# Causal attention: the next tile's scores go ahead of the turned output, the mask is laid into PSUM by matmul, and the tiles are written out

**Trace summary.** How to read it: one execution, slowest core, us unless ns; L and a number is a source line. 1 busy time by engine, 2 the same in 40 slices (tenths; PEclk the granted TensorE clock), 3 DMA queues, 4 the chain that set the end, 5 groups by cost and what they waited for, 6 DMA issues and landing times.

```text
span 1580.5 us, 32680 instructions
## 1 busy us (share of the span) xinstructions
PE 1398.2 (88%) x13476; PEld 990.6 (63%) x13476; DVE 906.1 (57%) x1902; ACT 712.5 (45%) x1175; POOL 270.9 (17%) x256
## 2 busy tenths in 40 slices
PE   6987766999999999999999999986765639999998
PEld 3665554565666666666666666664433328889887
DVE  2446775556476777677767776764566662223222
ACT  2331221333366666666666666652222233334331
POOL 0001220000101010100000000001111045455552
PEclk9998886999999999999999999997878759999999
DMA  7782000100000000000000000005223101111100
GB/s 265 309 312 56 0 0 1 42 0 0 22 23 23 23 23 23 22 23 22 21 9 21 19 22 23 2 2 105 42 40 53 27 26 54 41 40 40 43 37 28
DMA packets 101152, 74.36 MB, mean 47 GB/s; under 512 B 75444, under 2 KB 96692, under 8 KB 98740
## 3 DMA queue, kind: packets, MB, share of 16 engines
q1 hardware_dynamic: 99780, 72.05, 15.4%
q10 hardware_dynamic: 1264, 0.72, 0.2%
HBM read 66.99 MB, written 5.77 MB: 46 GB/s over the span
## 4 chain that ended last, share of the span: by engine, by line
PE 61%; issue 31%; DVE 3%; POOL 2%; ACT 2%; POOLq 0%; DVEq 0%; ACTq 0%
PE psS L1945 11%; PE psA L1725 8%; PE psS L1712 7%; PE psC L1739 6%; PE psD L1673 5%; PE psD L1680 5%; PE psB L1725 4%; PE psB L1667 2%; PE psB L1957 2%; PE psA L1957 1%; PE psC L1957 1%; PE psD L1957 1%; PE psB L1451 1%; PE psD L1451 1%; ACT arena L794 1%
## 5 line engine op out<-in xcount | busy, mean ns | idle before, releaser
L1174 DVE TENSOR_SCALAR_CACHE_REDUCE arena<-psS 128x1604 f32<-128x1604 f32 x128 | 234.1, 1829 | 160.3 <-PE psS L1712 160.3
L787 ACT ACTIVATE arena<-arena,least 128x1604 f32<-128x1604 f32 x128 | 209.0, 1633 | 29.3 <-DVE arena L1174 29.3
L1725 PEld LDWEIGHTS psA<-ident,arena 128*128 128x128 f32 x1024 | 114.6, 141 | 98.3 <-issue 68.6
L1725 PE MATMUL psA<-ident,arena 128*128 128x128 f32 x1024 | 162.6, 281 | 6.6 <-ACT arena L794 5.8
L1394 DVE TENSOR_TENSOR region<-region,psS 128x512 f32<-128x512 f32 x64 | 44.1, 688 | 146.3 <-POOL hid_low L613 95.4
L794 ACT ACTIVATE arena<-psA 128x512 f32<-128x512 f32 x128 | 76.5, 597 | 108.4 <-PE psA L1725 108.4
L1712 PE MATMUL psS<-relbuf,region 32*128 32x400 f32 (+1 forms) x1024 | 122.1, 546 | 0.6 <-ACT relbuf L775 0.6
L1739 PE MATMUL psC<-arena 128*32 128x128 f32 (+1 forms) x3328 | 115.5, 275 | 1.0 <-DVE cT L1198 1.0
L1725 PE MATMUL psB<-ident,arena 128*128 128x128 f32 (+1 forms) x640 | 112.6, 274 | 0.0
L1945 PE MATMUL psS<-x_high,w_high 128*128 128x512 f32 x256 | 100.9, 394 | 12.9 <-DVEq L1386 12.9
L1673 PE MATMUL psD<-region,x_wk 128*32 128x401 f32 x984 | 105.5, 500 | 0.8 <-DVE arena L1168 0.7
(11 more groups left out here) (320 smaller groups left out, 2712.6 us busy)
## 6 DMA issues: line engine op xcount, KB each, us to landing
arena<-in_ctx SPq DMA_DIRECT2D x8, 1664.0 KB, 7.1
arena<-in_ctxT SPq DMA_DIRECT2D x8, 1601.0 KB, 10.3
region<-in_ctxT SPq DMA_DIRECT2D x16, 600.0 KB, 4.0
region<-in_L_ffn_w12T SPq DMA_DIRECT2D x16, 512.0 KB, 4.2
rel_scratch<-relbuf SPq DMA_DIRECT2D x18, 256.0 KB, 3.6
region<-in_L_ffn_w3T SPq DMA_DIRECT2D x8, 512.0 KB, 5.8
relbuf<-rel_scratch SPq DMA_DIRECT2D x64, 64.0 KB, 2.5
region<-in_ctxT SPq DMA_DIRECT2D x16, 200.5 KB, 2.4
```

The lines of the kernel that those rows point to most:

```text
L787: act.activation(p4[p % 2], p4[p % 2], ACT.Exp, bias=least4[:, p % 2:p % 2 + 1], scale=-1.0, accum_out=total4[:, j, p:p + 1]).then_inc(sem ...
L1174: ts(p4[p % 2].rearrange("p (r k) -> p r k", r=QTR), psS[:, :].rearrange("p (r k) -> p r k", r=QTR)[:, :, 0:WQ], -1.0, None, ALU.mult, ALU ...
L1725: ins = pe.transpose((psA, psB)[g % 2][0:KEYS4[k], i_ * P:(i_ + 1) * P], p4[p % 2][:, k * P:k * P + KEYS4[k]], ident[:])
```

**Timings so far.**

| | before |
|---|---|
| time, median of three runs | 1581.32 us (1581.23 to 1582.61) |
| profiled execution: time / span | 1582.3 us / 1580.5 us |
| mean granted clock of TensorE | 0.934 of full |
| TensorE matmul busy | 1398.2 us (88%) |
| VectorE busy | 906.1 us (57%) |
| ScalarE busy | 712.5 us (45%) |
| GpSimd busy | 270.9 us (17%) |

**Task.**

```python
def _L0_attn_ref(x, wq_sem, wk_sem, wq_geo, wk_geo, wv, wo, k_sem_null, k_geo_null, v_null):
    ...
    ks_full = jnp.concatenate([ksn, ks], axis=2)
    kg_full = jnp.concatenate([kgn, kg], axis=2)
    v_full = jnp.concatenate([vn, v], axis=2)
    scores = jnp.einsum('bhqd,bhkd->bhqk', qs, ks_full).astype(jnp.float32) * sem_scale + jnp.einsum('bhqd,bhkd->bhqk', qg, kg_full).astype(jnp.float32) * geo_scale
    causal = jnp.tril(jnp.ones((t, t), dtype=bool))
    mask = jnp.concatenate([jnp.ones((t, 1), dtype=bool), causal], axis=1)
    scores = jnp.where(mask[None, None], scores, NEG)
    probs = jax.nn.softmax(scores, axis=-1).astype(v.dtype)
    out = jnp.einsum('bhqk,bhkd->bhqd', probs, v_full)
    out = out.transpose(0, 2, 1, 3).reshape(b, t, H * v_hd)
    return out @ wo
    ...
x = x + _L0_attn_ref(_layernorm(x, axis=-1), ...)
```

**Change tried.** On TensorE the scores of tile t + 1 are issued after the weighted values of tile t and ahead of the transposes of its output; those of tile 0 go ahead of the first tile. The causal mask no longer goes through VectorE: for each tile two matmuls of the identity with the mask (repeated over eight heads by a stride of zero) open the accumulation in the two score banks, as soon as the scores of the tile ahead have been read, and the score matmuls add to it. VectorE reads the masked scores from PSUM, for the maximum and for the subtraction. The loops over the tiles of TensorE, VectorE and ScalarE are written out in the program; GpSimd's loop stays.

```diff
--- before.py
+++ after.py
@@ -737,7 +737,7 @@
             act.wait_ge(sem("g_set"), 2)
             copy_norm(N2, twice=True, ps=psS)
             values(0, first=True)
-            with act.Fori(0, TILES - 1) as t:
+            for t in range(TILES - 1):
                 tile(t, True)
             tile(TILES - 1, False)
 
@@ -1023,10 +1023,10 @@
                     norm(t + 1, t + (N2 + 1))
                 dve.wait_ge(sem("a2_scores"), t + 1)
                 nul = psS[:, 1536:1536 + H]
-                ch(tt(w["s"], psS[:, 512:1536].rearrange("p (h k) -> p h k", k=LQ), bc(causal[:], 1, H), ALU.add))
-                ch(dve.tensor_reduce(mx[:, 0:H], w["s"], AX.X, ALU.max))
+                score = psS[:, 512:1536].rearrange("p (h k) -> p h k", k=LQ)
+                ch(dve.tensor_reduce(mx[:, 0:H], score, AX.X, ALU.max))
                 ch(tt(mx[:, 0:H], mx[:, 0:H], nul, ALU.max))
-                ch(tt(w["s"], w["s"], bc(mx[:, 0:H], 2, LQ), ALU.subtract))
+                tt(w["s"], score, bc(mx[:, 0:H], 2, LQ), ALU.subtract)
                 tt(w["nul"], nul, mx[:, 0:H], ALU.subtract).then_inc(sem("a2_s"), 1)
                 if before is not None:
                     result(before)
@@ -1047,7 +1047,7 @@
             norm(0, N2)
             queries_keys(0)
             tile(0, None, True)
-            with dve.Fori(1, TILES - 1) as t:
+            for t in range(1, TILES - 1):
                 tile(t, t - 1, True)
             tile(TILES - 1, TILES - 2, False)
             result(TILES - 1)
@@ -1577,7 +1577,14 @@
                     ins = project(ps2[n // 2][:, n % 2 * D:(n % 2 + 1) * D], a2_w[:, n])
                 ins.then_inc(sem("a2_proj"), 1)
 
-            def tile(t, before, more):
+            def mask(t):
+
+                for c in range(KC):
+                    mm(psS[:, 512 * (c + 1):512 * (c + 2)], ident[:], bc(causal[:], 1, HH), start=True, stop=False,
+                       skip_group_check=True)
+
+            def content(t):
+
                 pe.wait_ge(sem("a2_q"), t + 1)
                 pe.wait_ge(sem("a2_kbdG"), t + 1)
                 pe.wait_ge(sem("a2_kbdV"), t + 1)
@@ -1587,8 +1594,11 @@
                     for j in range(NJ):
                         r = slice(j * LQ, (j + 1) * LQ)
                         ins = mm(psS[r, 512 * (c + 1):512 * (c + 2)], qT[:, c, j, :],
-                                 work2["kbd"][:, j, c].rearrange("p h k -> p (h k)"), start=True, stop=True)
+                                 work2["kbd"][:, j, c].rearrange("p h k -> p (h k)"), start=False, stop=True,
+                                 skip_group_check=True)
                 ins.then_inc(sem("a2_scores"), 1)
+
+            def tile(t, before, more):
                 if more:
                     pe.wait_ge(sem("a2_vbd"), t + 1)
                     turn_norm(t + (N2 + 1), psS)
@@ -1598,18 +1608,26 @@
                     projected(t + 1)
                 if before is not None:
                     pe.wait_ge(sem("a2_done"), t)
+                if more:
+                    pe.wait_ge(sem("a2_s"), t + 1)
+                    mask(t + 1)
                 attn_turned(work2, "a2", t, (psC, psD))
                 if more:
                     values_of(psS[:, 0:512], a2_wv, t + 1).then_inc(sem("a2_v"), 1)
                 attn_weighted(work2, "a2", t, psC)
+                if more:
+                    content(t + 1)
                 attn_turned_out("a2", t)
 
             pe.wait_ge(sem("ld_w2"), 8 * 16)
             turn_norm(N2, psS)
             projected(0)
             values_of(psS[:, 0:512], a2_wv, 0).then_inc(sem("a2_v"), 1)
+            pe.wait_ge(sem("ld_const"), 7 * 16)
+            mask(0)
+            content(0)
             tile(0, None, True)
-            with pe.Fori(1, TILES - 1) as t:
+            for t in range(1, TILES - 1):
                 tile(t, t - 1, True)
             tile(TILES - 1, TILES - 2, False)
             attn_result("a2", TILES - 1, a2_wo)
```

**Predicted.** A chain across engines bounds each causal-attention round: 15.8 us, with 0.2 allowed, against 18.16. Seven rounds save 15 us, the last tile 1.2, less 2 for fetching code: 14 us saved, so 1567 us, range 1560 to 1574.5.

**Outcome.** The edit saved 1.6% of the run time.

The changed kernel takes 1555.91 us (median of four runs, 1554.19 to 1556.88) against 1581.72 us: 25.8 us less, a ratio of 0.9835 [0.9818, 0.9852]. The forecast was 1567 us, with a range of 1560 to 1574.5: the direction held, the gain was nearly twice as large. The profiled execution has a span of 1553.5 us (before: 1580.5) and a mean granted clock of 0.952 (before: 0.934).

A forecast was written before the change was run, and what follows sets the result against it.

The forecast's parts named there:

- one chain across engines: Causal attention: scores, transposes, copy, output projection, other projections, rotation, GpSimd's blocks and handoffs make a new round of 15.8 us.
- the scores at 4.2 us in the new round: First term of the new round: next tile's scores with null part, 219.31 to 223.52 us in the kernel before.
- VectorE's path: Within a causal-attention round: VectorE's key blocks, sums and next normalisation, claimed about as long as the 15.8 us chain.
- the 16.0 that it used: New causal-attention round: 15.8 us with 0.2 us allowed for slower tiles, set against 18.16 us before.
- The low rate: TensorE's causal-attention work at the slow tile's pace: round grows about 6.5 us to 22.3, time near 1610; slower 0.05.
- the 1.2 us forecast for its missing addition: Last causal-attention tile: saves another 1.2 us, beside the 15 us of the seven rounds.
- The addition taken off VectorE: Mask addition of 1.22 us per tile: most of its saving lost, as VectorE idles ahead of the rotation.
- The mask's matmuls: Two matmuls per tile on TensorE, about 0.9 us, before the turning of probabilities and off the chain.
- The early scores: Next tile's scores on TensorE start when operands are ready, at 216.62 instead of 219.31 us.
- The 2.7 us by which they had been held up: TensorE holds scores ready at 216.62 until 219.31 us, behind the turning of the normalised output.
- the 2 us taken off for fetching them: Written-out tile code: fetching it costs 2 us, subtracted from the forecast saving.

**Why the prediction was wrong in size and right in direction.**

The prediction added up one chain across engines for the new round, 15.8 us, and from it a gain of 14 us; the kernel gained 25.8 us.

**The main cause of the measured outcome** is TensorE's granted clock in the causal attention. In the kernel before TensorE stood still for 3.5 us in a round (3.50 to 4.43 us in the seven), waiting for the normalised output; the granted clock then fell to 0.50 (1.2 GHz), and the scores behind it, with those of the null key (their null part), took 4.2 us in the round shown. In the changed kernel the clock is 1.00 in every round, and the same work takes 2.45 us. The seven rounds, each from one tile's maximum over the scores to the next, went from 127.1 to 102.2 us. With the scores put back behind the turned output they took 120.2 us; with that order and matmuls that nobody reads put into the gap, 108.7 us at a granted clock of 1.00. So of what the order is worth in those rounds (18.0 us), 11.5 us come back by keeping TensorE at work, and 6.5 us are the order's own. These are profiled executions, the one with the filled gap being the fastest of four; by the median times of the same kernels it is 8.8 and 7.3 us. The other 6.9 us to the kernel before go with the mask and the written-out tiles together. With the tiles in loops the changed kernel's seven rounds took 102.3 us, so they are most likely the mask's; no run has the mask alone in the old order.

**The step that failed: the scores at 4.2 us in the new round.** The sum took the duration of the scores with their null part from the kernel before, where the clock was low, and carried it into an order in which the standstill ahead of them was gone; there they take 2.45 us at a granted clock of 1.00. 1.75 us too much in each of seven rounds is 12 us. The chain would then have closed at some 14.1 us instead of 15.8. The middle rounds take 14.85 us, since another path closes them: VectorE's rotation, key blocks, sums and next normalisation (9.82 us), and then TensorE's transposes and projections of it (5.03 us). The prediction had called VectorE's path about as long as its chain; with the scores at their measured time that path is the longer one, by some 0.8 us. 9.8 us of the miss are those rounds, 14.6 us on average against the 16.0 that it used.

**The low rate was taken as a risk only.** The prediction saw a slow output projection in one slower tile (1.77 us instead of 1.03) and priced the case that this pace spreads to TensorE's whole part of the chain, at about 1610 us; it called it unlikely because TensorE's gaps would shrink. The same reasoning gives a gain, and it was not put into the sum. The Trainium skill, page "TensorE: Matmul & The Clock Gate", Part 1, states that the low clock is the default and that activity releases it. The trace agrees: 0.50 after the standstill of 3.5 us, 1.00 in all rounds of the changed kernel, where TensorE waits 1.25 us at most in a middle round.

**The first tile was left out, the last was right.** The prediction counted rounds from one tile's mask addition to the next, and after the change from maximum to maximum. Up to the start of that work the first tile took 10.54 us before, from its first rotation, and 8.40 us after: a gain of 2.1 us, by its scores (1.94 instead of 3.68 us) and their null part (0.58 instead of 0.99 us). From that work to its added output the last tile took 14.55 us before and 13.17 us after; the 1.2 us forecast for its missing addition came, at 1.4 us.

**The addition taken off VectorE: right that its saving is lost.** VectorE idles 2.03 us in a round, waiting for the projections. With the addition back on VectorE and the mask's matmuls kept as unread work, that wait was 0.64 us, the middle rounds took the same 14.85 us and the kernel 1556.81 us.

**The mask's matmuls: right that they are off the chain, wrong in price and in effect.** They take 1.88 us a round, not 0.9. The estimate took two of the eight score instructions, which need 3.31 us at the low clock. But the eight of the trace are four matmuls in the program, and the two mask matmuls of the program are four instructions in the trace; and at full clock the eight take 1.94 us, the four of the mask 1.88 us. The Trainium skill, page "TensorE: Matmul & The Clock Gate", section "Why this matters for your kernels", states that matmuls with fewer than 128 output rows run concurrently when each output is put at PSUM partitions of its own, in steps of 32. The trace agrees for the scores, with 64 rows each: 0.24 us an instruction, against 0.47 for the mask's 128 rows. The matmuls also pay: with the mask back on VectorE and none issued, TensorE stood still for 2.17 us ahead of the scores in one round, which then took 3.68 us, and the kernel took 1564.7 us. With them issued and unread it took 1556.81 us: 7.9 us of the gain hang on TensorE having that work, not on its result. In the profiled executions the seven rounds took 110.5 us and 102.2 us.

**The early scores: right.** They start, with their null part, when GpSimd's key blocks are ready, at 216.32 against 216.22 us. The 2.7 us by which they had been held up are not what that is worth by itself: at the same clock, with the gap filled, the old order costs 0.7 us in a middle round (15.55 against 14.85 us), since the path over VectorE's normalisation closes the new round.

**The written-out tiles: no run shows the 2 us taken off for fetching them.** With the tiles back in loops the middle rounds took 14.87 to 14.89 us against 14.84 to 14.86, and the last output of the attention was added at 247.6 us against 246.8. That kernel took 1552.32 us against 1555.91; the difference lies behind the attention, where it took 1302.9 us, while the five kernels with written-out tiles took 1303.1 to 1306.2 us.

**The sum of the misses.** In the profiled executions, 27.0 us apart, the rounds gave 9.8 us more than the sum had, the first tile 2.1, the fetching 2 and the last tile 0.2; against it stand 1.1 us by which the unchanged rest took longer and 0.3 us by which the attention began later.

**What to carry to other kernels.**

A duration of TensorE read from behind a standstill is not a duration of the work: look at the granted clock of that very stretch before carrying it into a sum for another order. A change of order that closes TensorE's gap is worth the shorter chain and, besides, what the low clock added to the matmuls behind the gap; here the second was the larger, 11.5 against 6.5 us in the profiled executions and 8.8 against 7.3 us by the medians. And what a new piece of matmul work costs or brings may lie in keeping the engine at work: leave it in with its result unread to tell the two apart.

**What was not expected of the hardware.**

The length of the standstill alone does not tell whether the clock falls. It fell after 3.51 us ahead of the turned output in the kernel before and after 2.72 us with the old order in the changed kernel, and after 2.17 us ahead of the scores with the mask back on VectorE; it held after 2.49 us ahead of the changed kernel's first scores. With matmuls in the gap of the kernel before, standstills of 1.08 and 1.14 us were followed by the full clock, others of 1.07 and 1.08 us by a lower one, as were the three of 1.32 to 2.01 us. The time of that kernel scattered from 1567.85 us, at a mean granted clock of 0.949, to 1578.26 us, at 0.942.
